# Eight-core attention and ternary feed-forward: rotation tables on another queue, three hand-overs at later steps, and first weights in another order

## The edit

The rotation tables TAB are loaded by GpSimd at the start of a pair, ahead of the weights of q and k in the same queue, and no longer by SyncE at a pair's end. The rotations stand three steps after the projection's end and no longer two, but never past the pair's last step. Reciprocals move from 6 to 8 steps after a block's end, their store from 7 to 9, the loads of RB from 8 to 10, the scaling from 10 to 13, the store of the context from 11 to 14. In the layer norm the weights of q and k are loaded first, V's after the first normalised tile, the table after the sixth, the next pair's weights after the twelfth; V's ten early groups stand behind tiles 5 to 14 and no longer 1 to 10, and the first rotations behind tiles 11, 13 and 15. Squares of k use the buffer of q's from the second pair on. The first two quantised weight tiles come six output items later.

```diff
--- before.py
+++ after.py
@@ -70,8 +70,8 @@
     PRE[_lt] = []
     if _lt >= 1 and _lt % 4 == 0:
         PRE[_lt] += _item("q", 0, _lt // 4 - 1) + _item("k", 0, _lt // 4 - 1)
-    if 1 <= _lt <= 10:
-        PRE[_lt] += _item("V", 0, _lt - 1)
+    if 5 <= _lt <= 14:
+        PRE[_lt] += _item("V", 0, _lt - 5)
 PRE[LT - 1] += (_item("q", 0, 3) + _item("k", 0, 3) + _item("V", 0, 10, ("nq", 0)) + _item("V", 0, 11, ("nk", 0))
                 + _item("V", 0, 12, ("b1", 0)) + _item("V", 0, 13, ("b2", 0)) + _item("V", 0, 14)
                 + _item("V", 0, 15))
@@ -123,7 +123,7 @@
 for _s in range(NS):
     for _r in ENDS[_s]:
         if RING[_r][0] in ("q", "k"):
-            ROTS[_s + 2].append(RING[_r])
+            ROTS[min(_s + 3, _s // SPP * SPP + SPP - 1)].append(RING[_r])
 
 GAM = {}
 for _s in range(NS):
@@ -238,7 +238,7 @@
     CTXS = [at(f"CTXS{i}", [128, 512], F32, o) for i, o in enumerate((172032, 174080, 153600))]
     SUMS = [at("SUMS0", [128, 512], F32, 176128), sums1]
     RB = at("RB", [128, 512], F32, 178176)
-    GST = [at(f"GST{i}", [128, 1024], F32, 180224 + i * 4096) for i in range(2)]
+    GST = [at(f"GST{i}", [128, 1024], F32, o) for i, o in enumerate((180224, 184320))]
     TAB = at("TAB", [128, 2 * L], BF16, 188416)
     SQ = [at(f"SQ{i}", [128, L], BF16, 196608 + i * 4096) for i in range(2)]
 
@@ -281,8 +281,7 @@
 
     l_cb, l_cf, l_bq, l_bv, l_bo, l_x = sem("l_cb"), sem("l_cf"), sem("l_bq"), sem("l_bv"), sem("l_bo"), sems("l_x", 5)
     l_wqk, l_wv, l_wo = sems("l_wqk", 2), sem("l_wv"), sem("l_wo")
-    l_tab0, l_tab, l_swp, l_g = (sem("l_tab0"), sem("l_tab"), sems("l_swp", 4),
-                                        sems("l_g", 2))
+    l_tab, l_swp, l_g = sem("l_tab"), sems("l_swp", 4), sems("l_g", 2)
     l_ctx, l_st, l_hl, l_hlf = sems("l_ctx", 3), sems("l_st", 3), sems("l_hl", 3), sem("l_hlf")
     l_xt, l_s = sems("l_xt", 4), sems("l_s", 2)
     h_1, h_2, h_3, h_4 = sems("h_1", 2), sems("h_2", 2), sems("h_3", 2), sems("h_4", 2)
@@ -322,15 +321,12 @@
                 e.dma_start(out=SWP[q * 32:q * 32 + 32, c:c + 512],
                             in_=RAW[src:src + 32, rot_cols(kind, lb)]).then_inc(l_swp[n % 4], 16)
 
-        def load_tab(p):
-            if p >= 1:
-                e.wait_ge(v_rot, 8 * p)
-            e.dma_start(out=TAB[:, :], in_=rope_in.ap()[p * 128:(p + 1) * 128, :]).then_inc(l_tab, 16)
-
         def block_steps(s):
             b = BLOCK_END.get(s - 3)
             if b is not None:
                 e.wait_ge(v_sev, b + 1)
+                if b >= 2:
+                    e.wait_ge(h_2[b % 2], 16 * (b // 2))
                 e.dma_start(out=sum_d.ap()[b % 2:b % 2 + 1, :].rearrange("a (g c) -> (a g) c", g=4),
                             in_=bass.AP(SUMS[b % 2], 0, [[32 * 512, 4], [1, 512]])).then_inc(h_1[b % 2], 16)
             b = BLOCK_END.get(s - 4)
@@ -340,12 +336,14 @@
                     e.wait_ge(v_ra, b - 1)
                 e.dma_start(out=bass.AP(rsm, (b % 2) * 16, [[32, 128], [4, 4], [1, 4]]),
                             in_=bass.AP(sum_d, (b % 2) * 2048, [[4, 128], [512, 4], [1, 4]])).then_inc(h_2[b % 2], 16)
-            b = BLOCK_END.get(s - 7)
+            b = BLOCK_END.get(s - 9)
             if b is not None:
                 e.wait_ge(v_rcp, b + 1)
+                if b >= 2:
+                    e.wait_ge(h_4[b % 2], 32 * (b // 2))
                 e.dma_start(out=bass.AP(rec_d, (b % 2) * 1024, [[4, 128], [512, 2], [1, 4]]),
                             in_=bass.AP(rec, (b % 2) * 8, [[16, 128], [4, 2], [1, 4]])).then_inc(h_3[b % 2], 16)
-            b = BLOCK_END.get(s - 8)
+            b = BLOCK_END.get(s - 10)
             if b is not None:
                 e.wait_ge(h_3[b % 2], 16 * (b // 2 + 1))
                 if b >= 1:
@@ -354,7 +352,7 @@
                     e.dma_start(out=RB[h * 64:h * 64 + 64, :],
                                 in_=bass.AP(rec_d, (b % 2) * 1024 + h * 512, [[0, 64], [1, 512]])
                                 ).then_inc(h_4[b % 2], 16)
-            b = BLOCK_END.get(s - 11)
+            b = BLOCK_END.get(s - 14)
             if b is not None:
                 e.wait_ge(v_scl, b + 1)
                 p, qb = b // 4, b % 4
@@ -393,14 +391,11 @@
                 swaps("k", 0, (lt - 6) // 4)
         swaps("q", 0, 3)
         swaps("k", 0, 3)
-        load_tab(1)
         for s in range(NS + 1):
             block_steps(s)
             for r in ENDS.get(s, []):
                 if RING[r][0] in ("q", "k"):
                     swaps(*RING[r])
-            if s % SPP == SPP - 1 and s // SPP + 2 < NP:
-                load_tab(s // SPP + 2)
             if s == NS - 1:
                 load_ctx(0)
 
@@ -414,7 +409,7 @@
                 e.wait_ge(p_s, 2 * NS)
                 load_stage(0)
                 load_stage(1)
-            if k == 9:
+            if k == 17:
                 e.wait_ge(v_scl, 4 * NP)
                 load_stage(2)
             if k >= 4 and k % 4 == 0 and k // 4 + 2 < 8:
@@ -564,9 +559,10 @@
             elif kind in ("nq", "nk"):
                 m = kind[1]
                 e.wait_ge(v_sq, PIECE[m, p, 3] + 1)
+                sq = SQ[m == "k" and p == 0]
                 for lb in range(4):
                     t = e.matmul(bank[lb * 32:lb * 32 + 32, :], blk,
-                                 SQ[m == "k"][:, lb * 512:(lb + 1) * 512], start=True, stop=True)
+                                 sq[:, lb * 512:(lb + 1) * 512], start=True, stop=True)
                 t.then_inc(p_ring, 1)
             elif kind == "b1":
                 e.wait_ge(l_cf, 16)
@@ -764,6 +760,12 @@
                 src = bass.AP(pT[2 * (t % 2) + hf], 0, [[1024, 128], [128, 8], [1, 128]])
                 e.tensor_copy(dst, src).then_inc(v_xnt, 1)
 
+        def square(kind, p, n):
+            e.wait_ge(v_ring, USE[kind, p, n] + 1)
+            sq = SQ[kind == "k" and p == 0]
+            e.tensor_tensor(sq[:, n * 512:(n + 1) * 512], RAW[:, rot_cols(kind, n)],
+                            RAW[:, rot_cols(kind, n)], ALU.mult).then_inc(v_sq, 1)
+
         def ring_out(r):
             kind, p, n = RING[r]
             bank = R[BANK[r]]
@@ -776,9 +778,8 @@
                     e.wait_ge(v_rot, PIECE[kind, p - 1, n] + 1)
                 e.tensor_scalar(RAW[:, rot_cols(kind, n)], bank[:, :], bqk[:, b:b + 1], None, ALU.add
                                 ).then_inc(v_ring, 1)
-                e.wait_ge(v_ring, r + 1)
-                e.tensor_tensor(SQ[kind == "k"][:, n * 512:(n + 1) * 512], RAW[:, rot_cols(kind, n)],
-                                RAW[:, rot_cols(kind, n)], ALU.mult).then_inc(v_sq, 1)
+                if p == 0 or (kind, n) != ("k", 0):
+                    square(kind, p, n)
             elif kind == "V":
                 if n == 0:
                     e.wait_ge(l_bv, 16 * (p + 1))
@@ -791,6 +792,9 @@
             elif kind in ("nq", "nk"):
                 i = int(kind == "nk")
                 e.tensor_reduce(nmx[:, i:i + 1], bank[:, :], AX.X, ALU.max).then_inc(v_ring, 1)
+                if kind == "nq" and p >= 1:
+
+                    square("k", p, 0)
             elif kind == "b1":
                 e.tensor_reduce(mx[:, :], bass.AP(bank, 0, [[512, 1], [128, 2], [16, 2], [32, 4]]),
                                 AX.X, ALU.max).then_inc(v_ring, 1)
@@ -808,10 +812,7 @@
             cols = rot_cols(kind, lb)
             if lb == 0 and p >= 2:
                 e.wait_ge(p_s, 2 * SPP * (p - 1))
-            if p == 0:
-                e.wait_ge(l_tab0, 16)
-            else:
-                e.wait_ge(l_tab, 16 * p)
+            e.wait_ge(l_tab, 16 * (p + 1))
             e.wait_ge(l_swp[n % 4], 64 * (n // 4 + 1))
             e.tensor_tensor(ROT[p % 2][:, cols], RAW[:, cols], TAB[:, lb * 512:(lb + 1) * 512], ALU.mult
                             ).then_inc(v_rm, 1)
@@ -822,7 +823,7 @@
                             ).then_inc(v_rot, 1)
 
         def block_steps(s):
-            b = BLOCK_END.get(s - 10)
+            b = BLOCK_END.get(s - 13)
             if b is not None:
                 e.wait_ge(h_4[b % 2], 32 * (b // 2 + 1))
                 if b >= 2:
@@ -838,7 +839,7 @@
                 if b >= 2:
                     e.wait_ge(h_1[b % 2], 16 * (b // 2))
                 e.tensor_copy(SUMS[b % 2][:, :], SM[:, :]).then_inc(v_sev, 1)
-            b = BLOCK_END.get(s - 6)
+            b = BLOCK_END.get(s - 8)
             if b is not None:
                 e.wait_ge(h_2[b % 2], 16 * (b // 2 + 1))
                 if b >= 2:
@@ -894,9 +895,9 @@
                 turned(t - 1)
                 for r in ends_of(PRE[t - 1]):
                     ring_out(r)
-            if t in (7, 11, 15):
-                rotate("q", 0, (t - 7) // 4)
-                rotate("k", 0, (t - 7) // 4)
+            if t in (11, 13, 15):
+                rotate("q", 0, (t - 11) // 2)
+                rotate("k", 0, (t - 11) // 2)
         turned(LT - 1)
         late = ends_of(PRE[LT - 1])
         for r in late[:4]:
```

(19 more changed lines are left out.)

## The program it belongs to

```python
xn = layernorm(x)                                  # 2048 rows of 2048
q, k, v = (xn @ w.T + b for w in (wq, wk, wv))     # 32 heads of 64
q, k = apply_rope(q), apply_rope(k)   # first*cos - second*sin, second*cos + first*sin
attn = softmax(where(causal, q @ k.T / 8, -inf))
s = (attn @ v) @ wo.T + bo
quantize(w) = clip(round(w / (mean(abs(w)) + 1e-8)), -1, 1)
h = sigmoid(xn @ quantize(w1).T) * (xn @ quantize(w2).T)   # 5632 wide
g = silu(h @ quantize(w3).T)
out = x + s * g
```

## Where the time went without the edit

| what | before |
|---|---|
| time, median of 3 runs | 3459.58 us (3458.28 to 3460.12) |
| profiled execution, time | 3457.97 us |
| its span, slowest core | 3456.4 us |
| TensorE busy | 3236.3 us, 94% |
| VectorE busy | 1503.2 us, 43% |
| ScalarE busy | 919.3 us, 27% |
| chain that ended last | TensorE 76%, DMA 11%, VectorE 5% |

### Its profile

The page is one execution under the profiler, slowest core; times in us unless marked ns, Lnnn a source line. Parts: engine busy times, 40 slices in busy tenths (PEclk is TensorE's granted clock), DMA queues, the critical chain, the costliest instruction groups (busy, mean ns, idle before and its releaser), DMA issues.

```text
span 3456.4 us, 49117 instructions; the slowest of 8 cores (3431.7 to 3456.4 us)
## 1 busy us (share of the span) xinstructions
PE 3236.3 (94%) x18148; PEld 1357.4 (39%) x18148; DVE 1503.2 (43%) x2067; ACT 919.3 (27%) x1021; POOL 308.7 (9%) x498
## 2 busy tenths in 40 slices
PE   5898899889999786999999999999999999999999
PEld 2433333233333221344444444444444444444444
DVE  3556656664666474122333333366666641111111
ACT  5354455445544455100222222100000000000000
POOL 0001100110111011000111111111111110000000
PEclk9899999999999897999999999999999999999999
DMA  8346665665566666431444444444444444323221
GB/s 226 75 115 160 161 149 130 158 159 118 148 167 164 139 169 129 131 104 60 178 177 166 178 171 172 152 174 169 175 180 175 168 159 152 110 95 110 95 77 52
DMA packets 203419, 496.57 MB, mean 144 GB/s; under 512 B 75184, under 2 KB 117040, under 8 KB 174384
## 3 DMA queue, kind: packets, MB, share of 16 engines
q1 hardware_dynamic: 148256, 308.61, 26.7%
q0 software_dynamic: 49888, 176.19, 20.6%
q10 hardware_dynamic: 5040, 8.62, 0.7%
HBM read 453.74 MB, written 57.41 MB: 148 GB/s over the span
## 4 chain that ended last, share of the span: by engine, by line
PE 76%; DMA 11%; DVE 5%; issue 4%; SPq 2%; ACT 1%; DVEq 0%; ACTq 0%; POOLq 0%
PE PP L704 35%; PE PP L723 18%; PE PP L673 6%; PE R L553 6%; PE R L560 4%; DMA GST<-w 4%; PE CX L622 3%; PE psA L595 2%; DMA rsm<-sum_d 2%; DMA SWP<-RAW 2%; SPq L322 1%; DVE gacc L920 1%; DMA sum_d<-SUMS 1%; DMA XB<-x 1%; ACT PB L502 1%
## 5 line engine op out<-in xcount | busy, mean ns | idle before, releaser
L704 PE MATMUL PP<-XNT,T 128*128 128x512 bf16 x5632 | 1215.9, 379 | 2.1 <-DVE SOUT L930 2.1
L704 PEld LDWEIGHTS PP<-XNT,T 128*128 128x128 fp8e4 x5632 | 550.9, 98 | 666.6 <-issue 2.6
L723 PE MATMUL PP<-W3R,HL 128*128 128x512 fp8e4 x2816 | 607.9, 379 | 1.1 <-DVE HIDS L963 1.1
L553 PE MATMUL R<-XNT,WQK 128*128 128x512 bf16 x2048 | 512.9, 397 | 4.1 <-DVE XNT L765 2.9
L502 ACT ACTIVATE PB<-psA,negm 128x1024 bf16<-128x1024 f32 x320 | 329.2, 1029 | 606.6 <-PE psB L595 587.7
L723 PEld LDWEIGHTS PP<-W3R,HL 128*128 128x128 bf16 x2816 | 275.5, 98 | 333.6 <-issue 1.6
L963 DVE TENSOR_TENSOR HIDS<-PP,SIG 128x512 bf16<-128x512 f32 x176 | 121.7, 691 | 620.5 <-PE PP L704 620.5
L519 ACT ACTIVATE SIG<-PP 128x512 bf16<-128x512 f32 x176 | 105.1, 597 | 1021.5 <-PE PP L704 1021.5
L502 ACT ACTIVATE PB<-psB,negm 128x1024 bf16<-128x1024 f32 x320 | 326.9, 1022 | 0.0
L622 PE MATMUL CX<-PB,VB 128*32 128x512 bf16 (+3 forms) x2560 | 187.6, 370 | 134.3 <-DVE SUMS L840 104.4
L553 PEld LDWEIGHTS R<-XNT,WQK 128*128 128x128 bf16 x2048 | 188.9, 101 | 302.8 <-issue 132.0
(11 more groups left out here) (76 smaller groups left out, 1761.6 us busy)
## 6 DMA issues: line engine op xcount, KB each, us to landing
WST<-w SPq DMA_DIRECT2D x176, 1024.0 KB, 5.9
GST<-w POOLq DMA_DIRECT2D x176, 512.0 KB, 5.9
hid_d<-HIDS POOLq DMA_DIRECT2D x176, 128.0 KB, 2.6
HL<-hid_d SPq DMA_DIRECT2D x7, 2816.0 KB, 12.8
XB<-x SPq DMA_DIRECT2D x16, 1024.0 KB, 12.6
WQK<-wqk POOLq DMA_DIRECT2D x32, 512.0 KB, 9.3
SWP<-RAW SPq DMA_DIRECT2D x512, 32.0 KB, 3.1
RB<-rec_d SPq DMA_DIRECT2D x128, 128.0 KB, 4.5
```

Source lines behind the costliest of these rows:

```text
L553: t = e.matmul(bank[:, :], WQK[p % 2][:, w + dt * 128:w + dt * 128 + 128], XNT[:, dt * L + n * 512:dt * L + n * 512 + 512], start=(dt == 0 ...
L704: t = e.matmul(PP[u % 4][:, w * 512:(w + 1) * 512], T8[ht % 2][:, c:c + 128], XNT[:, dt * L + lb * 512:dt * L + lb * 512 + 512], start=(dt ...
L723: return e.matmul(PP[n % 4][:, q * 512:(q + 1) * 512], HL[j % 3][:, h * 256 + (lt % 2) * 128:h * 256 + (lt % 2) * 128 + 128], W3R[:, o:o + ...
```

## On the chip

Change in run time: +1.8%.

The kernel became slower: 1.0176 times the time before, 95% interval 1.0152 to 1.0201. The profiled execution took 3522.06 us (span 3520.5 us) against 3457.97 us (span 3456.4 us), 64.1 us more. Executions in which one die ran at a lower clock are left out of every ratio here.

What follows compares the result with a forecast made beforehand. The prediction took TensorE to bound the kernel, with the change acting only up to 1480 us. From 3460 us it took 25, 10 and 5 us off and added 30 us for the table: 3450 us, range 3410 to 3485.

Steps and rivals of the forecast that it cites:

- the 25 us of removed waits: In attention, TensorE's waits on VectorE shrink as sums, spread reciprocals and swapped rows get one to three steps more: 25 us gained.
- the 10 us of a fuller clock: TensorE's matmuls run at a fuller clock: 10 us gained.
- the table's 30 us: At eleven pair starts the 1 MB table makes the weight tile 2 to 4 us later: 30 us lost.
- The queue as its mechanism: The table stands ahead of q and k weights and the weight tile in GpSimd's queue, adding 2 to 4 us.
- 117 of TensorE's 134 us of waits: Waits in eleven pairs whose chain runs through weight tiles, counted from 21.3 us in two pairs; mostly not relaxed.
- a passing on of waits, to the weight tiles: Relaxed waits only pass to weight tiles, each pair start costs 4 us more: 3485 us; slower had chance 0.32.
- The layer norm: At the start, the second long x transfer shortens without V's weights, four V groups move later: 5 us gained.

## Afterwards

### Why the prediction was wrong

The forecast was 3450 us, within 3410 to 3485 us; the kernel takes about 3520 us, 1.0176 times the time before. Three steps of the sum failed: the 25 us of removed waits brought nothing, the 10 us of a fuller clock went the other way, and the table's 30 us, near what it costs alone, became about twice that beside the later steps.

**The main cause: the 1 MB rotation table is loaded at a pair's start, together with the weights of q and k (two loads that write 512 KB each) and the weight tiles that VectorE waits for, and it costs more beside late hand-overs.** Moving the table alone costs 1.0076. With the table and the later steps both in place the kernel takes 1.0166 times the time before; with everything but the table move it took 3465.97 us in one execution, where the kernel before took 3464.3 us (median of 3449.1 to 3496.0 us). With the table three steps earlier and all else as in the kernel after, the ratio is 1.0052.

**The sign and place of the table's price: right. The queue as its mechanism: wrong.** The prediction said that the table stands in GpSimd's queue ahead of weights and weight tile, which makes that tile 2 to 4 us later at eleven pair starts, and priced this at 30 us. The tile issued behind the weights did become slower by that much: 8.9 us before, 12.1 us with the table alone moved, 11.8 us in the kernel after (means over eight cores and six pair starts; at three more of the eleven the next tile comes 14 us or more behind the weights). But it is not the queue. With the table on SyncE's queue, at nearly the same moment, this tile takes 12.4 us and the kernel 1.0159; on GpSimd's queue, but three steps earlier, they are 9.0 us and 1.0052. It is the moment. This agrees with what the Trainium skill says in "DMA: Bandwidth & Descriptors", section "Issuing engines are not separate DMA queues": transfers of all issuing engines run on the same 16 DMA engines and interleave; by that sentence, 1.0159 on the one queue and 1.0176 on the other agree. The kernel before had an earlier landing: its table was issued 6.1 us ahead of the weights in the mean of eight pair starts, now 0.5 us ahead.

**What the later steps add at the same pair starts.** A tile issued 4 to 5 us ahead of the weights took 6.5 us before and 8.3 us after. That is not the table's doing: with the table alone moved this tile took 5.1 us, with the later steps alone 7.5 us, with everything but the table move 8.5 us, and with table and later steps together 8.5 us. So the table slows the tile behind it and the later steps slow the one ahead, and in the kernel after VectorE meets both. Its wait for tiles was 76.4 us before, 90.0 us with the table alone, 87.7 us with the later steps alone, and 123.4 us with both.

**The size of the table's price: half.** 30 us was near the 26 us that it costs alone. In the whole kernel it is about twice that, since the later block hand-overs worsen it: with only these put back, the ratio falls to 1.0077. The prediction summed the parts as if they were apart.

**The removed waits: nothing gained instead of 25 us.** The later steps alone make 1.0014 (0.9971 to 1.0056). The forecast took 117 of TensorE's 134 us of waits as out of reach, scaled up from two pairs; the eleven pairs with weight tiles hold 90 us, so there was more to gain and still nothing came. The wait for the block sums did shrink, 48.5 to 22.7 us as the mean of the cores, but VectorE then waited 11.3 us more for weight tiles and 11.8 us more for spread reciprocals. In the fifth pair, where V's weights are loaded as well, the wait only changed its name. The chain of the kernel after there:

```profile
482.83 10.58 DMA sum_d<-SUMS
...
496.29 13.64 DMA SWP<-RAW
...
510.02 0.42 DVE ROT L817
```

Before, a burst at the same place, without the table so close, held the sums for 13.79 us, and TensorE waited 8.15 us for a mask behind them; now it holds the swapped rows for 13.64 us, and TensorE waits 13.06 us for the copy behind their rotation. The prediction had a passing on of waits, to the weight tiles, as its strongest rival, at 3485 us; that priced it too low and left out reciprocals and swapped rows.

**The clock: the wrong sign.** The prediction gave back 10 us by matmuls at a fuller clock. TensorE is busy 3277.6 us against 3236.3 us for the same 18148 matmuls, so 41.3 of the 64.1 us more are slower matmuls and 22.8 us are more idle time. Two pairs of heads, the seventh and the eighth, show it, first before, then after, in the view of stretches:

```profile
629.00:716.00 87.00, 74.68 (x544) 25.82 (x542) 52.83 (x96) 39.17 (x41) 11.14 (x22) 0.92 0.62 154
716.00:798.00 82.00, 72.39 (x522) 25.10 (x522) 51.97 (x93) 38.98 (x40) 9.98 (x19) 0.94 0.61 146
```

```profile
633.00:726.00 93.00, 76.48 (x527) 25.96 (x526) 52.47 (x94) 38.84 (x41) 10.64 (x21) 0.89 0.58 142
726.00:822.00 96.00, 81.93 (x536) 26.70 (x538) 52.90 (x96) 39.18 (x41) 11.85 (x23) 0.84 0.62 141
```

The mean granted clock, a mixture of 2.4 and 1.2 GHz, falls from 0.94 to 0.84 in the second of them, and TensorE is busy 81.93 instead of 72.39 us with nearly the same number of matmuls. Behind a wait the fall can be seen: in the kernel after, TensorE works without a gap at a granted clock of 1.00 (2.4 GHz) in the first stretch below; the second follows 5.04 us of idle time for a copy behind a tile and has 0.50 (1.2 GHz) throughout, the third, right behind it, 0.62.

```profile
474.86:477.13 2.27, 2.27 (x15) 0.90 (x18) 1.02 (x1) 2.12 (x2) 0.70 (x2) 1.00 0.29 11
654.38:656.70 2.32, 2.32 (x17) 0.51 (x18) 2.22 (x4) 0.00 (x0) 0.00 (x0) 0.50 0.65 164
656.71:660.04 3.33, 3.33 (x13) 1.13 (x17) 0.44 (x1) 2.12 (x2) 0.53 (x1) 0.62 0.56 158
```

The Trainium skill, "TensorE: Matmul & The Clock Gate", section "HAM oscillation — how this bites in real kernels", tells of matmul groups that start at the low clock each time a DMA wait stands before them; this trace agrees: its chain has ten projection matmuls in 2.27 us in the first of these stretches, and nine in 3.33 us in the third.

```profile
474.86 2.27 PE R L548 x10
...
656.71 3.33 PE R L548 x9
```

**The layer norm: right in direction, as far as it shows.** 5 us were forecast. That part alone gave 3451.61 and 3457.91 us, 9.6 us under the median before but inside the spread of its executions; attention started 9.3 us earlier.

**Left open:** by which path the later hand-overs slow the tile ahead of the weights and make the table dearer. SyncE's wait for the scaled context at the context's store grew from 6.2 to 95.1 us, and its wait for the stored reciprocals from 106.5 to 150.6 us, both ahead of swaps in its list. With the later steps alone the first of these was 87.1 us as well, and the kernel took no longer, so that wait by itself costs nothing. Whether the delay comes from SyncE's list or from the transfers of reciprocals that now fall into a pair's first steps, no run tells apart.

### What to carry to other kernels

Place a large transfer by the moment at which nothing urgent is in flight; another queue does not take it out of the way. Moving a hand-over by some steps gains only if no other transfer of the same list or burst then ends last: look for the next wait in line, and at which steps the moved ones now fall. Price changes of one pipeline together, as parts of 26 and 5 us made over 50. Count a wait of TensorE twice, once as idle time and once in the clock of the matmuls behind it: here 22.8 us more idle time came with 41.3 us more matmul time. And before naming the transfer that a burst slows, look at all cores and at the runs with one part changed: here two starts of one core make the tile ahead of the table look slowed by it, and the runs with one part changed say otherwise.

### What the runs showed of the hardware that was not expected

- A 512 KB tile issued 4.2 us ahead of a 1 MB table and two 512 KB weight loads landed after 5.1 us in the mean of 64 transfers, sooner than the 6.5 us that it took with the table issued ahead of it or just behind; the first tile issued behind them took 12.1 us instead of 8.9 us. Being first did protect it from that burst.
- The queue did not matter: with the same 1 MB table issued at nearly the same moment by GpSimd or by SyncE, the tile behind the weights took 11.8 and 12.4 us.
- With late hand-overs, the table at a pair's start and rotations after two steps, waits for 32 KB swaps (median 3.1 us to land before) summed to 158.1 us, the longest 17.5 us.
